# The rows of a routed token's two experts, sorted by place and gathered in two rounds

## The diff under test

Each token's two places are sorted: `sorted_pos[:, 0]` holds the lower, `sorted_pos[:, 1]` the higher one, and the two weights are swapped where the places are. This is done by small operations on VectorE in the closing stage (before the expert weights of chunk 3), on buffers of the assignment that are no longer in use. As a token's two experts differ, its lower place is always in experts 0 to 6. GpSimd reads from `stores_due` how many stores of each `yout` buffer cover the tiles up to `tend[6]`, waits for those on both counters (a tiny operation behind each wait records that), and gathers the lower rows of all 16 token tiles; the higher rows are gathered once all 39 tiles are stored. VectorE adds all lower rows first, and then the higher rows, pair by pair. SyncE also fills the last 24 tiles of `y_dram` during the three scans that have a shared expert beside them, one tile of 256 KB, DRAM to DRAM, at every fourth step.

```diff
--- before.py
+++ after.py
@@ -221,6 +221,11 @@
         first = sb("first", [P, E])
         posf = sb("posf", [P, 2, TT])
         pos = sb("pos", [P, 2, TT], I32)
+        order, share, other = totals[:, 0:2, :], upto[:, 0:2, :], place[:, 0:2, :]
+        sorted_pos = sb("sorted_pos", [P, 2, TT], I32)
+        slots_used = sb("slots_used", [P, 1])
+        stores_due = sb("stores_due", [P, 1], I32)
+        past_due = sb("past_due", [P, 2])
         past = sb("past", [P, NT, E])
         tidf = sb("tidf", [P, NT])
         tid = sb("tid", [P, NT], I32)
@@ -254,14 +259,14 @@
         ps_g, ps_u = ps_gu[:, 0, :], ps_gu[:, 1, :]
         ps = [ps_01[:, 0, :], ps_01[:, 1, :]]
 
-        names = """consts win_in const_dve const_act const_dve2 zeroed da_zero
+        names = """y_filled consts win_in const_dve const_act const_dve2 zeroed da_zero
             ctx_in xn_in xt_in bn_stats bn_aggr ln1 rstd_ok shift_ok z_ok tz_ok gate_ok inproj xp_ok conv tanh_u u_ok
             xproj_ok xdbl_ok bc_stored dt_ok dtv_ok e1_ok ln_ok x_ok corr_ok delta_ok y_init
             front_ok da_ready dbu_first dbu_ready scan_done da_n scan_n prod_ready y_pe
             yg x1_ok mean_ok xc_ok sq_ok var_ok ln2 rs_ok xnorm xh_ok xl_ok logits lg_ok top_ok topi_ok
             gap_ok e2_ok den_ok p1_ok tsg sgt_ok x1_ps x1tok_ok x16_ps x16_ok x16_stored
             g_ready u_ready g_used u_used tanh_done hi_done hlo_done down_done fin_ok base_out
-            prep_hi prep_lo experts_hi experts_lo hot_ok prefix_ok assigned scattered listed_in rows_ok list_ps listed_ok
+            prep_hi prep_lo experts_hi experts_lo hot_ok prefix_ok assigned scattered listed_in rows_ok list_ps listed_ok sorted_ok due_ok
             xt_ps xt_ok eg_ready eu_ready etanh_done egs_done eh_done ehi_done elo_done ht_ps ht_ok edown_done y_ok
             base_in late_in first_sum summed out_done""".split()
         s = {n: sem(n) for n in names}
@@ -274,9 +279,11 @@
         list_in = [sem(f"list_in{i}") for i in range(2)]
         y_out = [sem(f"y_out{i}") for i in range(2)]
         gathered = [sem(f"gathered{i}") for i in range(TT // 2)]
+        gathered_late = [sem(f"gathered_late{i}") for i in range(TT // 2)]
         ps_y = (ps_g, ps_u)
         NCONST = 16 * 16
         ASSIGN = 15
+        SORTED = 8
 
         def fills(row, c):
 
@@ -463,6 +470,9 @@
                 load_down(b, 0)
                 load_down(b, 1)
                 for u in range(SL):
+                    if u % 4 == 3:
+                        i = NT - 1 - (ET * 2 * b + u // 4)
+                        sp.dma_start(y_dram[i * P:(i + 1) * P, :], w_raw[i % CH][:, 0:DI]).then_inc(s["y_filled"], 16)
                     if u == 2 and b >= 1:
                         store_base(b - 1)
                     if u % ET == 0 and ET <= u < SL - ET:
@@ -541,6 +551,7 @@
                              yout[:, slot, :]).then_inc(y_out[slot], 16)
 
 
+            sp.wait_ge(s["y_filled"], 16 * NP * (B - 1))
             sp.wait_ge(s["base_out"], 16 * ET * (B - 1))
             sp.wait_ge(s["u_ready"], CH * B)
             sp.wait_ge(s["experts_lo"], PIECES)
@@ -1432,6 +1443,25 @@
                 ve.wait_ge(done, 14)
                 ve.tensor_scalar(tid[:], tidf[:], float(E - 1), None, ALU.min).then_inc(done, 1)
 
+
+            def sort_choices():
+
+                done = s["sorted_ok"]
+                ve.wait_ge(s["assigned"], ASSIGN)
+                for k, op in enumerate((ALU.min, ALU.max)):
+                    ve.tensor_tensor(sorted_pos[:, k], posf[:, 0], posf[:, 1], op)
+                for k, op in enumerate((ALU.is_lt, ALU.is_gt)):
+                    ve.tensor_tensor(order[:, k], posf[:, 0], posf[:, 1], op)
+                ve.tensor_scalar(past[:, :, 0], index[:, :, 0], 2.0, tend[:, E - 2:E - 1], ALU.mult, ALU.is_lt)\
+                    .then_inc(done, 1)
+                ve.wait_ge(done, 1)
+                ve.tensor_reduce(slots_used[:], past[:, :, 0], AX.X, ALU.add).then_inc(done, 1)
+                for k in range(2):
+                    ve.tensor_tensor(share[:, k], weight[:, 0], order[:, k], ALU.mult).then_inc(done, 1)
+                    ve.tensor_tensor(other[:, k], weight[:, 1], order[:, 1 - k], ALU.mult).then_inc(done, 1)
+                ve.wait_ge(done, 6)
+                ve.tensor_scalar(stores_due[:], slots_used[:], 16.0, None, ALU.mult).then_inc(done, 1)
+                ve.tensor_tensor(weight[:], share[:], other[:], ALU.add).then_inc(done, 1)
 
             def low_piece(j):
                 e, src, cols, at, step, raw = piece(j)
@@ -1575,6 +1605,8 @@
                 if c == NP - 1:
                     ve.wait_ge(s["listed_in"], 16)
                     ve.tensor_copy(rows_f[:], rows_i[:]).then_inc(s["rows_ok"], 1)
+                if c == 3:
+                    sort_choices()
                 if c == NP:
                     ve.wait_ge(s["list_ps"], 1)
                     ve.tensor_copy(listed[:], ps[1][:, 0:NT]).then_inc(s["listed_ok"], 1)
@@ -1591,20 +1623,24 @@
                 expert_step(2 * t + 2, 0)
             h_turned(NT - 1, 0)
 
+            def combine(h, k):
+                for t in last_order[2 * h:2 * h + 2]:
+                    last = ve.scalar_tensor_tensor(out=base_tile(t), in0=y_of[k][:, t, :],
+                                                   scalar=weight[:, k, t:t + 1], in1=base_tile(t),
+                                                   op0=ALU.mult, op1=ALU.add)
+                last.then_inc(s["summed" if k else "first_sum"], 1)
+
+            ve.wait_ge(s["sorted_ok"], SORTED)
+            ve.wait_ge(s["base_in"], 16 * (TT - ET - 2))
             for h in range(TT // 2):
-                pair = last_order[2 * h:2 * h + 2]
-                ve.wait_ge(s["base_in"], 16 * (TT - ET - 2))
-                if 0 in pair:
+                if 0 in last_order[2 * h:2 * h + 2]:
                     ve.wait_ge(s["late_in"], 32)
-                ve.wait_ge(gathered[h], 64)
-                for k in range(2):
-                    if k == 1:
-                        ve.wait_ge(s["first_sum"], h + 1)
-                    for t in pair:
-                        last = ve.scalar_tensor_tensor(out=base_tile(t), in0=y_of[k][:, t, :],
-                                                       scalar=weight[:, k, t:t + 1], in1=base_tile(t),
-                                                       op0=ALU.mult, op1=ALU.add)
-                    last.then_inc(s["summed" if k else "first_sum"], 1)
+                ve.wait_ge(gathered[h], 32)
+                combine(h, 0)
+            for h in range(TT // 2):
+                ve.wait_ge(gathered_late[h], 32)
+                ve.wait_ge(s["first_sum"], h + 1)
+                combine(h, 1)
 
 
         @block.gpsimd
@@ -1669,12 +1705,20 @@
                 pool.indirect_dma_start(xst[:, i % 2, :], None, x16_dram, rows(ap=listed[:, i:i + 1], axis=0))\
                     .then_inc(list_in[i % 2], 16)
 
+            pool.wait_ge(s["sorted_ok"], SORTED)
+            due = pool.value_load(stores_due[0:1, 0:1], min_val=16, max_val=16 * (NT // 2))
+            for i in range(2):
+                pool.wait_ge(y_out[i], due)
+                pool.tensor_tensor(past_due[:, i:i + 1], eps[:], one[:], ALU.mult).then_inc(s["due_ok"], 1)
+            pool.wait_ge(s["due_ok"], 2)
+            for n, t in enumerate(last_order):
+                pool.indirect_dma_start(y_of[0][:, t, :], None, y_dram, rows(ap=sorted_pos[:, 0, t:t + 1], axis=0))\
+                    .then_inc(gathered[n // 2], 16)
             pool.wait_ge(y_out[0], 16 * ((NT + 1) // 2))
             pool.wait_ge(y_out[1], 16 * (NT // 2))
             for n, t in enumerate(last_order):
-                for k in range(2):
-                    pool.indirect_dma_start(y_of[k][:, t, :], None, y_dram, rows(ap=pos[:, k, t:t + 1], axis=0))\
-                        .then_inc(gathered[n // 2], 16)
+                pool.indirect_dma_start(y_of[1][:, t, :], None, y_dram, rows(ap=sorted_pos[:, 1, t:t + 1], axis=0))\
+                    .then_inc(gathered_late[n // 2], 16)
 
 
 # ---- launch: one core; numpy only lays data out ----
```

## What the kernel has to compute

```python
x = x + tanh(g_xattn[0]) * ssm(ctx_1024, layernorm(x), ...)
x = x + tanh(g_ffn[0]) * moe(layernorm(x), ...)

def moe(hidden_states, router_weight, gate_up_proj, down_proj, sh_gate_w, sh_up_w, sh_down_w, shared_gate_w):
    x = hidden_states.reshape(-1, h)
    shared = einsum('ti,hi->th', silu(x @ sh_gate_w.T) * (x @ sh_up_w.T), sh_down_w)
    probs = softmax(x @ router_weight.T)
    top_v, top_i = top_k(probs, 2)
    top_v = top_v / top_v.sum(axis=-1, keepdims=True)
    combine = (one_hot(top_i, 8) * top_v[..., None]).sum(axis=1)
    out = zeros_like(x)
    for e in range(8):
        gate, up = split(x @ gate_up_proj[e].T)
        out = out + silu(gate) * up @ down_proj[e].T * combine[:, e:e + 1]
    return out + sigmoid(x @ shared_gate_w.T) * shared
```

## The kernel as it stood

| | |
|---|---|
| time, median of 3 runs | 1238.72 us (1225.39 to 1240.21) |
| the profiled execution's own time | 1226.36 us |
| span of the profile | 1224.3 us |
| mean granted TensorE clock | 0.918 |
| busy: PE, DVE, POOL, ACT | 82%, 70%, 44%, 43% |

### One profiled run, no edit

How to read it: one execution, slowest core, us unless ns; L and a number is a source line. 1 busy time by engine, 2 the same in 40 slices (tenths; PEclk the granted TensorE clock), 3 DMA queues, 4 the chain that set the end, 5 groups by cost and what they waited for, 6 DMA issues and landing times.

```text
span 1224.3 us, 13899 instructions
## 1 busy us (share of the span) xinstructions
PE 1004.7 (82%) x4476; PEld 488.8 (40%) x4477; DVE 856.6 (70%) x1117; ACT 528.0 (43%) x801; POOL 540.9 (44%) x281
## 2 busy tenths in 40 slices
PE   5456567799999999999998998957788999999920
PEld 1112122444443444444443443523335666666610
DVE  4899997889998789998789995272553333333334
ACT  3664435654435564444655443242433333343300
POOL 0276651378871367890358891166001111111055
PEclk7697888599999999999999999988899999999965
DMA  4355531353312452331343323486664222222267
GB/s 173 140 181 205 175 134 52 98 172 120 111 61 64 155 186 89 122 101 61 123 172 121 120 86 124 173 186 87 241 209 143 86 86 86 86 81 82 60 192 263
DMA packets 54253, 159.28 MB, mean 130 GB/s; under 512 B 8419, under 2 KB 8944, under 8 KB 53184
## 3 DMA queue, kind: packets, MB, share of 16 engines
q1 hardware_dynamic: 47472, 140.06, 34.9%
q0 software_dynamic: 6736, 18.66, 5.4%
HBM read 127.98 MB, written 30.71 MB: 130 GB/s over the span
## 4 chain that ended last, share of the span: by engine, by line
PE 57%; DVE 21%; issue 8%; DMA 5%; ACT 4%; POOL 2%; SPq 0%; DVEq 0%; POOLq 0%; ACTq 0%
PE ps_gu L670 12%; PE acc L794 12%; PE acc L611 9%; PE acc L692 7%; DVE land L1273 7%; PE ps_gu L819 6%; DVE land L1262 5%; POOL land L1676 2%; DMA w<-x_up 2%; DMA wup<-up_split 2%; DVE land L1187 2%; PE ps_gu L580 2%; DVE land L1283 2%; PE ps L782 1%; PE ps L632 1%
## 5 line engine op out<-in xcount | busy, mean ns | idle before, releaser
L1627 POOL TENSOR_TENSOR land<-land 128x1024 f32<-128x1024 f32 x124 | 377.0, 3046 | 210.9 <-DVE land L1247 101.8
L670 PE MATMUL ps_gu<-xh,wup 128*128 128x512 f16 x704 | 222.0, 384 | 48.5 <-DVE mbuf L1360 25.8
L1273 DVE TENSOR_TENSOR_SCAN land<-ps,land 128x512 f32<-128x512 f32 x192 | 226.9, 1209 | 0.4
L959 ACT ACTIVATE ps<-land,amat 128x512 f32<-128x512 f32 x192 | 132.5, 691 | 207.1 <-DVE land L1273 207.1
L611 PE MATMUL acc<-w,ident 128*128 128x512 f32 x384 | 183.8, 601 | 12.8 <-DVE w L1283 12.7
L794 PE MATMUL acc<-land,wup 128*128 x936 | 153.4, 314 | 0.0
L1669 POOL DMA_INDIRECT xst<-x_dram,listed x39 | 37.3, 956 | 243.3 <-PE ps L782 210.2
L670 PE MATMUL ps_gu<-xl,wup 128*128 128x512 f16 x352 | 135.4, 385 | 0.0
L670 PEld LDWEIGHTS ps_gu<-xh,wup 128*128 128x128 f16 x704 | 69.6, 99 | 159.0 <-issue 69.3
L611 PE MATMUL acc<-land,ident 128*128 128x512 f32 x128 | 77.5, 742 | 63.5 <-DVE land L1283 63.5
L1283 DVE TENSOR_TENSOR w<-land 128x1024 f32<-128x1024 f32 x96 | 117.5, 1224 | 3.9 <-PE acc L611 1.3
(11 more groups left out here) (179 smaller groups left out, 1467.6 us busy)
## 6 DMA issues: line engine op xcount, KB each, us to landing
land<-bc_dram SPq DMA_DIRECT2D x32, 1024.0 KB, 5.6
wup<-up_split SPq DMA_DIRECT2D x44, 512.0 KB, 3.4
y_dram<-wdown SPq DMA_DIRECT2D x39, 256.0 KB, 2.0
w<-w_raw SPq DMA_DIRECT2D x11, 768.0 KB, 5.2
wdown<-down_split SPq DMA_DIRECT2D x32, 256.0 KB, 2.7
w<-x_up SPq DMA_DIRECT2D x10, 704.0 KB, 5.5
up_split<-wup SPq DMA_DIRECT2D x11, 512.0 KB, 2.6
land<-x_up SPq DMA_DIRECT2D x6, 704.0 KB, 6.2
```

The source lines that it names most:

```text
L670: last = pe.matmul(bank[:], wup[:, slot, at:at + P], rhs[:, k, :], start=(n == 0), stop=(n == UPS // 2 - 1), skip_group_check=True)
L959: act.activation(ps[n], delta[:, e, :], ACT.Exp, scale=amat[:, e, 2 * t + n:2 * t + n + 1])\
L1273: ve.tensor_tensor_scan(st[:, e % 2, n, :], ps[n], dbu[:, e % 2, n, :], 0.0, ALU.mult, ALU.add).then_inc(s["scan_n"], 1)
L1627: pool.tensor_tensor(dbu[:, e % 2, :, :], du[:, e:e + 1, :].broadcast_to([P, 2, L]), bc[:, t % 2, 0:2, :], ALU.mult).then_inc(s["dbu_ready ...
```

## Expected

GpSimd's issue of the gathers was taken to bound the end. Tail minus 22 us, fills and sort plus 1: 21 us less, giving 1205 off the profiled run or 1218 off the median; predicted 1213 us, range 1200 to 1225.

## Timing with the edit

Change in run time: -1.3%.

| | before | after |
|---|---|---|
| median (runs) | 1236.36 us (4: 1225.39 to 1240.21) | 1215.20 us (4: 1212.11 to 1216.68) |
| ratio, 95% interval | | 0.9871 [0.9833, 0.9909] |
| span of the profile | 1224.3 us | 1213.1 us |
| start of ScalarE's last copy of an expert tile | 1170.60 us | 1174.25 us |
| from there to the end of the span (the tail) | 53.7 us | 38.9 us |

The kernel is 1.3% faster, by 0.9% to 1.7% (by the ratio and its interval; the two medians of the table lie 1.7% apart, and against 19 later runs of the kernel before, with a median of 1228.1 us, the 1215.20 us are 1.1% less). In the pair of profiles the tail is 14.85 us shorter, and what lies ahead of it 3.65 us longer.

What follows compares the result with a forecast made beforehand.

Steps and rivals of the forecast that it cites:

- GpSimd's issue sets the tail, at 1.3 us for each gather: End of the kernel: 32 gathers of expert rows, 40.6 us for 31 steps, 1.31 us each, bound by GpSimd's issue.
- The first 16 fit into GpSimd's idle stretch of 29 us: Before the last expert tile is stored: 16 gathers need 21 us, GpSimd idles 29.30; stores of experts 0 to 6 done.
- The tail becomes 22 us shorter: End of the kernel: late gathers end about 21 us earlier, the last pair waits 1.4 us less; minus 22 us.
- VectorE adds the lower rows in time, so they cost nothing: Closing sums: 16 sums, 11.5 us, from about 1168.5 to 1181 us, done before the second pair of late rows lands.
- From the last issue to VectorE's start stays at about 4 us: After the last gather: 4.04 us until VectorE starts its last sums, with no change to this wait counted.
- About 6 us from VectorE's four last sums to the span's end: Very end: after 2.86 us for VectorE's four sums, about 6 us more until the span's end at 1224.3 us.
- Fills and sort together 1 us: Scans and closing stage: 24 fills, about 2.0 us of DMA each, and some 13 small VectorE operations; charged 1 us together.
- The strongest rival: Scans: fills delay weight and B/C loads 2 us in 24 slots, 48 us against 22: 1265 us; over 2% slower 0.05.
- a starting point between two: Whole kernel: 21 us less gives 1205 us off the profiled 1226.36, 1218 off the median; the forecast said 1213.

## Review

### Why the prediction was right in direction and too large in its gain

The prediction said 1213 us in 1200 to 1225 and called the gain close to 2%, most likely under it; measured were 1215.20 us (ratio 0.9871, interval 0.9833 to 0.9909). The main cause is that 16 of the 32 gathers left the tail. With only their early start undone (sort, fills and both rounds of sums kept), the stretch from ScalarE's last copy of an expert tile to the end went from 38.9 us back to 56.6, and the ratio to the kernel before from 0.9871 to 1.0051 [1.0019, 1.0082].

- **GpSimd's issue sets the tail, at 1.3 us for each gather:** right for most of it. An issue took about 0.95 us, with 0.3 us between two, before and after, and the last one came 15.46 us sooner after ScalarE's last copy; the two costs below came on top.
- **The first 16 fit into GpSimd's idle stretch of 29 us:** right. They ran from 1148.5 to 1168.3 us, and GpSimd then waited 8.93 us more. The wait for the stores of experts 0 to 6 took nothing away from that stretch: the first gather started 1.6 us after the last gather of expert input had started.
- **The tail becomes 22 us shorter:** this term was mis-sized; it became 14.85 us shorter (53.7 to 38.9). The sum had 16 steps (21 us) and two sums fewer (1.4 us), and left out two costs, of 5.2 and 2.2 us.
- **VectorE adds the lower rows in time, so they cost nothing:** this is the step that failed. They were done in time, but they held GpSimd. The prediction had them run until about 1181 us beside late gathers that start at 1173.55, and put that overlap at nothing. VectorE ran 16 sums without a pause from 1171.86 to 1182.54 us, and the first late gather, issued once the last stores had landed, took 6.12 us instead of 0.95: 5.2 us of the missing 7.5. With the sums put back pair by pair, so that VectorE was idle at that moment, the same gather took 0.94 us and the tail 35.4; with a wait of VectorE for its own last pair between pairs, sums unchanged, 0.94 us and 34.5. In the kernel before, VectorE added at most four rows at a time, with a wait among them, and no gather took over 1.45 us; so the trace of before showed the hold only as tenths of a microsecond.
- **From the last issue to VectorE's start stays at about 4 us:** missed by 2.24 us (6.28 measured). The output stores no longer spread over 32 gathers but stand beside 16: in the time of two issues there were two gathers and one store of 256 KB before, and there are two gathers and two stores now. The DMA engines were already at a share of 0.90 before (290 GB/s from 1184 to 1200 us) and were again now (297 GB/s from 1184 to 1209), so they had little left for a third more; the prediction did not look at this row. With the stores held back until all sums were done, the late gathers landed in 3.5 to 3.9 us to the last one, and VectorE started 3.54 us after it.
- **About 6 us from VectorE's four last sums to the span's end:** a misreading without effect on the forecast. The sums start at 1218.11 us and end at 1220.97, so 3.3 us are left; the 6 us run from their start.
- **Fills and sort together 1 us:** right within what can be measured. A fill took 3.8 us to land and not 2.0, but nothing near waits for it; the fills alone gave 0.9997 [0.9974, 1.0019]. The sort took VectorE from 845.28 to 846.75 us; the lag behind the kernel before was 3.4 us when the closing stage began and 3.7 us at the first matmul of the experts, so in this pair of profiles it cost the path 0.3 us at most.

The strongest rival, fills that delay the loads of the scans by 2 us each, is refuted by the run with the fills alone: the B/C loads landed in 5.3 us there, 5.6 without fills. That the forecast time nevertheless came within 2.2 us of the measured one is partly luck: a gain that was too large was taken off a starting point between two. From the profiled execution's own 1226.36 us the forecast was 1205, and the changed kernel never ran under 1212; medians of the kernel before lay anywhere between 1228 and 1239.

The profiled executions differ by only 11.2 us in span because the one after lost 3.65 us ahead of the tail, most of it in two stretches of some 3.4 us where TensorE's granted clock was 0.50, the 1.2 GHz level, while before it was 1.00 at the same work. Of the six profiles with the fills in place, two had a mean clock of 0.83 from 424 to 434 us and from 586 to 596, one only in the second, and three had 1.00 in both; what sets these stretches was not tried.

### What to carry to other kernels

Work moved off the end is worth its steps only if the engine that issues them stays free: look at what the engine that was relieved will now do at that very moment, and beside whom. When VectorE is given a long block of sums just as GpSimd has gathers to issue, break the block with waits, or put it where GpSimd is idle; here a wait between pairs took 4.4 us off the tail. When transfers are pressed into less time, look at the share of the DMA engines first, and count the landing again with the stores that now stand beside them.

### What the runs showed of the hardware that was not expected

An unbroken stream of 16 VectorE operations, each only 0.7 us long, held the issue of one indirect DMA on GpSimd for 5.2 us, to 0.8 us after the stream's end; pauses made by a wait on VectorE's own semaphore, which lengthened four sums from 2.73 us to between 2.93 and 2.99, let the gathers through at 0.94 to 1.24 us. These were operations with two float32 inputs in SBUF. Beside four such operations in a row, in the kernel with the sums pair by pair, a gather's issue took 1.14 us.

The Trainium skill, page "SBUF — State Buffer", section "SBUF: two separate sides", tells of a cause that would fit: VectorE and GpSimd share a pair of ports under an exclusive lock, which a VectorE operation takes in a mode that uses two ports, or with two inputs in SBUF against a GpSimd operation that reads SBUF; in the first case GpSimd cannot write the descriptors of its DMAs. The example of the Trainium skill is a DMA of about 620 ns that takes about 3100 ns beside a copy on VectorE; this case's trace agrees in kind, with 0.95 and 6.12 us. No run here shows the lock itself, or which of the two cases this is. The Trainium skill has the lock held for one instruction, which fits the 1.14 us beside four operations in a row. Beside the stream of 16 the gather waited through eight operations, 5.3 us, and there the measurement decides.

A gather of 256 KB landed 3.5 to 3.9 us after its issue without stores beside it and up to 6.4 us with them, in the kernel with the pauses.
